# Context matmuls ahead of the first transposes, tile 1 transposed later, nine looked-up tables in tile 2

## The edit

Six of the eight context matmuls go ahead of the first transposes of tile 0, into the two `acc` banks in turn; ScalarE copies their results before anything else but the first `far` and the mask. The other two stay in chunk 3. In tile 0 the repeat of tile 1's rows goes behind step 6 of chunk 2, and the two halves of its transposes behind step 5 and step 6. Tile 2 looks up nine tables in place of six, so it gathers 30 fields in place of 33; a third pick and a third selection are placed for it in tile 1.

```diff
--- before.py
+++ after.py
@@ -51,10 +51,12 @@
 EXT = FIELDS + 1
 CTX, H1, H2 = 16, 512, 256
 HALF, CTX_PARTS = BATCH // 2, 2 * H1 // 128
+CTX_EARLY = 6
 Z_RING = 7
 
 
-HOT, HOT_LATER = 12, 6
+LOOKED_UP = [18, 12, 9, 6, 6, 6, 6, 6]
+HOT = 12
 
 SUM_AT = {(1, 5): 4, (1, 6): 4, (2, 1): 4, (2, 2): 4, (2, 5): 4, (2, 6): 4,
           (3, 1): 4, (3, 2): 4, (3, 3): 4, (3, 4): 3}
@@ -68,15 +70,15 @@
 LAST_H2_AT = [(3, 4), (3, 5)]
 LAST_Y_AT = (3, 6)
 
-PICK_AT = [(1, 2), (1, 3)]
+PICK_AT = [(1, 2), (1, 3), (1, 4)]
 HOT_AT = (0, 3)
-SELECT_AT = [(2, 0), (2, 1)]
+SELECT_AT = [(2, 0), (2, 1), (2, 2)]
 FIRST_SELECT_AT = [(0, 1), (0, 3), (0, 5), (1, 0)]
-REPEAT_AT = (2, 3)
-TURN_AT = [(2, 3), (2, 4)]
+REPEAT_AT = [(2, 6), (2, 3)]
+TURN_AT = [[(2, 5), (2, 6)], [(2, 3), (2, 4)]]
 DIAGONAL_AT = 1
 B_GROUPS = [1, 2, 4]
-CTX_AT = [3, 5]
+CTX_AT = [(3, 3), (3, 5)]
 EARLY_FIELDS = 34
 
 BLOCK = 10
@@ -97,7 +99,7 @@
 
     small = sum(is_small(table.shape[0]) for table in tables)
     banks = small // PER_BANK
-    assert small == banks * PER_BANK and HOT <= small
+    assert small == banks * PER_BANK == LOOKED_UP[0] and HOT == LOOKED_UP[1]
     lines = [table.shape[0] // BLOCK for table in tables[:small]]
 
     with ExitStack() as ctx:
@@ -230,7 +232,7 @@
 
         def looked_up(t):
 
-            return (small, HOT)[t] if t < 2 else HOT_LATER
+            return LOOKED_UP[t]
 
         def all_gathered(t):
 
@@ -468,10 +470,10 @@
                         if (q, s) == HOT_AT and t:
                             small_hot(t + 1)
                         select_at = SELECT_AT if t else FIRST_SELECT_AT
-                        if (q, s) in select_at:
+                        if (q, s) in select_at[:looked_up(t + 1) // PER_BANK]:
                             k = select_at.index((q, s))
                             small_select(t + 1, k, wide[k])
-                        if (q, s) == REPEAT_AT:
+                        if (q, s) == REPEAT_AT[t > 0]:
                             repeat(t + 1)
 
             small_setup()
@@ -529,10 +531,13 @@
 
             def keep_context(n):
 
+                bank = acc[n % 2] if n < CTX_EARLY else top_ps
                 act.wait_ge(ctx_done, n + 1)
-                nc.scalar.copy(ctx_h1[:, n // 2, n % 2 * HALF:(n % 2 + 1) * HALF], top_ps[:, 0:HALF]
+                nc.scalar.copy(ctx_h1[:, n // 2, n % 2 * HALF:(n % 2 + 1) * HALF], bank[:, 0:HALF]
                                ).then_inc(ctx_ready, 1)
 
+            for n in range(CTX_EARLY):
+                keep_context(n)
             act.wait_ge(bias_in, 16)
 
             nc.scalar.copy(y_sb[:, 0, 0:1], bt2_sb[0:1, 0:1]).then_inc(top_ready, 1)
@@ -585,9 +590,9 @@
                 if c:
                     keep_x1g(c - 1)
                     keep_g(c - 1)
-                if t == 0:
-                    keep_context(2 * q)
-                    keep_context(2 * q + 1)
+                if (t, q) == (0, 3):
+                    for n in range(CTX_EARLY, CTX_PARTS):
+                        keep_context(n)
                 if q == 0 and t >= 2:
                     keep_h1(t - 2)
                     keep_h2(t - 2)
@@ -654,6 +659,8 @@
                 pe.wait_ge(z_ready, STEPS * c + s + 1)
                 if s == 0:
                     wait(pe, x1g_ready, c - 1)
+                if c < 2 and s == 0:
+                    pe.wait_ge(ctx_ready, CTX_EARLY)
                 rows, slot = ROWS[s], s % Z_RING
                 for g in range(GROUPS):
                     last = nc.tensor.matmul(acc[c % 2][:, g * OUT:(g + 1) * OUT],
@@ -781,11 +788,11 @@
 
             def context(n):
 
+                bank = acc[n % 2] if n < CTX_EARLY else top_ps
                 if n == 0:
                     pe.wait_ge(ctx_in, 32)
-                    pe.wait_ge(small_rows, banks)
-                wait(pe, ctx_ready, n)
-                nc.tensor.matmul(top_ps[:, 0:HALF], wt1_ctx[:, n // 2 * 128:(n // 2 + 1) * 128],
+                wait(pe, ctx_ready, n - 1 if n < CTX_EARLY else n)
+                nc.tensor.matmul(bank[:, 0:HALF], wt1_ctx[:, n // 2 * 128:(n // 2 + 1) * 128],
                                  ctx_sb[:, n % 2 * HALF:(n % 2 + 1) * HALF],
                                  start=True, stop=True).then_inc(ctx_done, 1)
 
@@ -793,17 +800,17 @@
                 c = CHUNKS * t + q
                 for s in range(STEPS):
                     weigh(c, s)
-                    if t == 0 and s in CTX_AT:
-                        context(2 * q + CTX_AT.index(s))
+                    if t == 0 and (q, s) in CTX_AT:
+                        context(CTX_EARLY + CTX_AT.index((q, s)))
                     if s == 0:
                         if c:
                             pair_sums(c - 1)
                         turn_x(t, q)
                     if t + 1 < TILES:
-                        if (q, s) in PICK_AT and t:
+                        if t and (q, s) in PICK_AT[:looked_up(t + 1) // PER_BANK]:
                             pick_next(t + 1, PICK_AT.index((q, s)))
-                        if (q, s) in TURN_AT:
-                            turn_s(t + 1, TURN_AT.index((q, s)))
+                        if (q, s) in TURN_AT[t > 0]:
+                            turn_s(t + 1, TURN_AT[t > 0].index((q, s)))
                     last_layers(t, q, s)
 
             pe.wait_ge(hot_ready, 1)
@@ -811,6 +818,8 @@
             for k in range(banks):
                 pe.wait_ge(small_in[k], 16 * PER_BANK)
                 pick_blocks(0, k, first_banks[k])
+            for n in range(CTX_EARLY):
+                context(n)
             pe.wait_ge(ident_in, 16)
             pe.wait_ge(rows_repeated, 3)
             pe.wait_ge(small_rows, banks)
```

## The computation

```python
e = jnp.stack([tbl_f[ids[:, f]] for f in range(39)], axis=1)      # (1024, 39, 16)
for W in (W0, W1):                       # W0 (39*39, 128), W1 (39*128, 128)
    z = jnp.einsum('bmd,bnd->bdmn', e, Xi)                        # Xi is e, then the first result
    Xi = jnp.einsum('bdp,po->bod', z.reshape(B, 16, -1), W)
    res.append(Xi)
z = jnp.sum(jnp.concatenate(res, axis=1), axis=-1)                # (1024, 256)
h = jnp.concatenate([z, dense_ctx], axis=1)                       # (1024, 272)
h = jnp.maximum(h @ W_top1 + b_top1, 0.0)                         # 512
h = jnp.maximum(h @ W_top2 + b_top2, 0.0)                         # 256
y = h @ W_top3
```

## Baseline

| what | value |
|---|---|
| time, median of 3 runs | 450.75 us (449.23 to 451.27) |
| the profiled execution: time, span | 451.54 us, 449.7 us |
| TensorE matmul busy | 410.5 us, 91% of the span |
| GpSimd busy | 263.1 us, 58% |
| VectorE busy | 224.0 us, 50% |
| ScalarE busy | 138.7 us, 31% |
| mean granted TensorE clock | 0.973 |

### Profiler output for the unedited kernel

One profiled execution on the slowest core, in us unless ns is written; L12 is line 12 of the kernel. 1 busy time (PEld: TensorE's weight loads), 2 busy tenths in 40 slices (PEclk: granted clock), 3 DMA queues, 4 the chain that ended last, 5 costly groups with the idle time before them and its releaser, 6 DMA issues.

```text
span 449.7 us, 9910 instructions
## 1 busy us (share of the span) xinstructions
PE 410.5 (91%) x4132; PEld 389.0 (87%) x4132; DVE 224.0 (50%) x389; ACT 138.7 (31%) x254; POOL 263.1 (58%) x250
## 2 busy tenths in 40 slices
PE   0618799899799999999999999999999999999987
PEld 0517688799799999989999999999998999999976
DVE  0755946266445483448445654547353934544110
ACT  3020133542333324232233243333423232322321
POOL 6777778777787777777777777777772000000000
PEclk9957989999999999999999999999999999999989
DMA  5725689978267624664277506761474327440000
GB/s 164 182 63 147 196 234 276 268 215 238 72 182 224 192 63 124 218 188 132 53 222 226 161 10 197 222 202 41 133 218 155 111 64 238 151 150 1 1 1 0
DMA packets 46527, 66.72 MB, mean 148 GB/s; under 512 B 9540, under 2 KB 17712, under 8 KB 46355
## 3 DMA queue, kind: packets, MB, share of 16 engines
q1 hardware_dynamic: 38507, 63.91, 45.2%
q0 software_dynamic: 7872, 2.03, 4.0%
q10 hardware_dynamic: 104, 0.16, 0.2%
HBM read 12.39 MB, written 0.00 MB: 28 GB/s over the span
## 4 chain that ended last, share of the span: by engine, by line
PE 69%; POOL 19%; issue 7%; DMA 2%; DVE 2%; ACT 1%; DVEq 0%
PE acc L659 34%; POOL rows_sb L337 19%; PE top_ps L704 13%; PE wide L688 6%; PE top_ps L726 3%; PE wide L640 2%; PE xg_ps L704 2%; PE xg_ps L670 2%; PE wide L770 2%; DMA rows_sb<-in_tbl,ids_sb 1%; PE top_ps L717 1%; PE top_ps L716 1%; DVE h_sum L455 1%; ACT h_sb L571 1%; PE top_ps L735 1%
## 5 line engine op out<-in xcount | busy, mean ns | idle before, releaser
L337 POOL DMA_INDIRECT rows_sb<-in_tbl,ids_sb x246 | 262.9, 1069 | 77.1 <-issue 74.7
L659 PE MATMUL acc<-w_sb,z_sb 117*128 117x128 f32 (+1 forms) x1792 | 234.1, 279 | 1.7 <-DVE z_sb L438 1.5
L659 PEld LDWEIGHTS acc<-w_sb,z_sb 117*128 117x128 f32 (+1 forms) x1792 | 215.2, 193 | 10.4 <-issue 4.6
L438 DVE TENSOR_TENSOR z_sb<-b_sb,a_sb 117x512 f32<-117x512 f32 x192 | 128.5, 688 | 106.9 <-PE acc L659 92.4
L562 ACT COPY g_sb<-wide 128x320 f32<-128x320 f32 x124 | 74.4, 754 | 63.5 <-PE wide L688 62.1
L704 PE MATMUL top_ps<-g_sb,w_sb 128*128 128x128 f32 x546 | 72.2, 275 | 0.0
L704 PEld LDWEIGHTS top_ps<-g_sb,w_sb 128*128 128x128 f32 x546 | 66.5, 192 | 0.0
L555 ACT COPY x1g_sb<-acc 128x512 f32<-128x512 f32 x32 | 18.8, 588 | 73.7 <-PE acc L659 73.1
L688 PE MATMUL wide<-xd_sb,x1g_sb 32*128 32x80 f32 x1024 | 36.3, 278 | 2.8 <-issue 1.6
L688 PEld LDWEIGHTS wide<-xd_sb,x1g_sb 32*128 32x128 f32 x1024 | 31.5, 186 | 7.1 <-ACT x1g_sb L555 2.0
L438 DVE TENSOR_TENSOR z_sb<-s_sb,a_sb 78x512 f32<-78x512 f32 x32 | 22.1, 689 | 28.9 <-DMA a_sb<-s_sb 18.9
(11 more groups left out here) (72 smaller groups left out, 194.5 us busy)
## 6 DMA issues: line engine op xcount, KB each, us to landing
b_sb<-s_sb SPq DMA_DIRECT2D x192, 234.0 KB
a_sb<-s_sb SPq DMA_DIRECT2D x94, 78.0 KB
rows_sb<-in_tbl,ids_sb POOLq DMA_INDIRECT x246, 4.4
hot_ids_sb<-in_hot_ids SPq DMA_DIRECT2D x6, 384.0 KB
small_ids_sb<-in_small_ids SPq DMA_DIRECT2D x1, 1152.0 KB, 6.1
wt_sb<-in_wt SPq DMA_DIRECT2D x2, 512.0 KB
hot_ids_sb<-in_hot_ids SPq DMA_DIRECT2D x1, 768.0 KB
hot_tables<-in_tbl SPq DMA_DIRECT2D x8, 78.1 KB
```

The source lines that it names most:

```text
L337: nc.gpsimd.indirect_dma_start(rows_sb[:, u, f * DIM:(f + 1) * DIM], None, tables[f], bass.IndirectOffsetOnAxis(ap=ids_sb[:, t, f:f + 1], ...
L438: nc.vector.tensor_tensor(z_sb[0:rows, slot, :], shifted, a_sb[0:rows, q % 2, :], ALU.mult).then_inc(z_ready, 1)
L659: last = nc.tensor.matmul(acc[c % 2][:, g * OUT:(g + 1) * OUT], z_sb[0:rows, slot, g * 128:(g + 1) * 128], w0_sb[0:rows, s, :], start=(s = ...
```

## On the chip

New time over old: 1.0207, so slower.

The changed kernel took 459.9 us (median of 4 runs, 458.05 to 460.72) against 450.39 us before: a ratio of 1.0207, with a 95% interval of 1.0155 to 1.0259. It is 2% slower. The profiled execution took 460.72 us with a span of 458.9 us; that of before had 449.7 us, so the two traces differ by 9.2 us, and the medians by 9.5 us. The ratios of this document compare with runs of the kernel before that were taken beside each experiment; three of those 38, at 458.0 to 459.58 us, count as slow runs and are left out.

The account below looks back on a forecast made before the run. Tile 2's gathers were the bound, with a ceiling of 3.7 to 4 us; TensorE's 6.8 us of earlier readiness, less the start's delay, put the sum near or just under it: 3.2 us gained, 447.6 us, between 445.6 and 450.2.

Parts of the forecast that it names:

- TensorE's own chain: Up to tile 2's first transposes: the chain that must follow the earlier gathers; work taken off it makes TensorE ready earlier.
- the four context matmuls of chunks 1 and 2: Tile 0: taking these out of the chunks gives 4.2 us, at 1.06 us each; chunk 0's two are worth nothing.
- ScalarE's copies: Copies of tile 1, no longer held back behind a context copy: about 1 us more gained.
- 2.8 us early at tile 2: TensorE would be ready 6.8 us earlier than before, some 2.8 us before tile 2's gathered rows, before the start's cost.
- The start: Six context matmuls from near 24.5 us to 33 to 35 us would delay chunk 0 by 2 to 3.5 us.
- slow weighing in chunk 0: The thinner chunk 0 of tile 0 at a lower clock: up to 1 us more; 3 us in the slower case.
- a slower time of about 453 us: Case of half clock through all six matmuls and again in chunk 0; chance of over 0.5% slower: 0.07.
- Three gathers fewer: Tile 2: its repeat and first transposes come 3.7 to 4 us earlier, with gathers 1.24 us apart.
- the ceiling of the gain: At tile 2's first transposes: earlier gathers allow at most 3.7 to 4 us of gain.

## Review

### Why the prediction was wrong

The forecast was 447.6 us, 3.2 us faster; measured were 459.9 us against 450.39 us. The main cause of the loss: six context matmuls ahead of the first transposes delay the start by 5.85 us; with it SyncE's issue behind the largest weights of the last layers moves from 69.54 to 76.14 us, takes 10.73 us in place of 8.31, and SyncE is held until 88.17 us, so the loads of tile 1's first chunk leave at 88.29 us in place of 80.28. TensorE, which has won back all but 1.46 us of the delay by the end of chunk 2, then waits 5.06 us for them and works at half clock (granted 0.50) behind the wait. The context part alone, moved without the rest, made 458.0 us (ratio 1.0179); the change without it made 451.08 us (ratio 1.0008). And the changed kernel with nothing altered but those weights, issued at about 20 us in place of behind tile 0's last chunk, took 450.34 us (ratio 1.0013), with the first transposes still at 38.14 us. With only the start mended, by issuing the context loads earlier, it took 453.56 us: the full loss needs both the late start and SyncE's hold, and either edit takes most of it away.

- The step that failed most: that TensorE's own chain is all that must follow the gathers, so that work taken off it is time won. The forecast gave 4.2 us for the four context matmuls of chunks 1 and 2, about 1 us for ScalarE's copies, and had TensorE 2.8 us early at tile 2. The work was in fact saved (from 5.85 us late to 1.46 us, 4.39 us of the 5.2), but no time came of it, because between chunk 3 and tile 1 there is a third chain, SyncE's, to which the forecast gave no term. In the kernel before it was free at 79.31 us, 1 us before it issued the loads at 80.28 us, and the first product from them was done some 3 us before TensorE weighed it (an estimate from the trace): beyond that an earlier TensorE could only meet it. The sharpest evidence is the run with the context loads issued ahead of the later tiles' ids: the first transposes were only 0.8 us late, six context matmuls were gone from the chunks, TensorE waited 3.23 us for tile 1's products, and the kernel took 453.56 us, still 0.6% slower.
- The start was mis-sized. The forecast let the six begin near 24.5 us and end near 33 to 35 us, which at its 2.1 us for one at half clock needs the clock back on the way, for 2 to 3.5 us of delay. No run shows a start at 24.5 us. The context load landed at 27.00 us, all six ran at 0.50 (10.60 us in all), and the first transposes, at 0.50 too, were 5.85 us late. The forecast had named a start some 6 us late, with slow weighing in chunk 0, as the way to a slower time of about 453 us; but the late start alone is not the loss, as the run with only the weights issued early shows (450.34 us).
- Half clock behind a wait at this place was not in the sum; the forecast allowed for slow weighing in chunk 0 alone. From the pair sums of chunk 2 (the 32 matmuls that close a chunk) to those of tile 1's chunk 0 the changed kernel lost 9.65 us against the kernel before: 5.06 us are the wait, and the remaining 4.59 us come with the clock of 0.50 up to about 106 us (from the pair sums of chunk 3 to the next ones it took 11.36 us; before, 7.88 us). The Trainium skill, page "TensorE: Matmul & The Clock Gate", section "HAM oscillation — how this bites in real kernels", tells of a loop in which the engine comes out of each DMA wait at the lower clock; the trace agrees for this one wait, with 0.60 over the wait and 0.50 behind it.
- Three gathers fewer: they landed earlier, as forecast, but no time came of it. With the context part undone the repeat of tile 2 began at 114.86 us in place of 118.08 us, 3.2 us earlier (3.7 to 4 us were forecast). The selections, now three, then held TensorE for 1.58 us in the execution profiled, with half clock behind it, and the time did not move (451.08 us). In the changed kernel the repeat at 122.74 us had no wait for the gathers, so what the forecast took for the ceiling of the gain never bound.
- Part of what the forecast aimed at exists: with both the context loads and the weights early the kernel took 448.15 us (ratio 0.9941, interval 0.9910 to 0.9971), and tile 2's first transposes began at 117.25 us in place of 119.08 us, 1.83 us earlier, about half of the 3.7 to 4 us.

Not tried apart: the order on SyncE's queue and the DMA traffic of the 3.6 MB; the edit that moved the weights takes away both. The traces split the delay, though. With the weights early tile 1's loads were issued 8.47 us earlier than in the changed kernel (79.82 against 88.29 us) and then took 4.36 us to the first product in place of 7.82 us. So the held issue is the larger part, 8.47 of 11.93 us, and the slower way from issue to product 3.46 us; that this second part is the traffic is not shown.

### What to carry to other kernels

Before work is taken off the busy engine, look for every chain that meets it at the next border, the queue that issues its loads included; here one that was free only 1 us ahead of its use turned the saved work into a wait. A wait can cost more than its length, when the engine comes out of it at half clock: here 5.06 us became 9.65. An idle gap on an engine is free only if the work's inputs are there when it opens and what follows the gap does not have to wait for the end of that work.

### What the runs showed of the hardware

- TensorE was busy without a gap from 27.00 us through the six context matmuls (17 rows deep) to 37.53 us, and the granted clock stayed at 0.50, its lower level of 1.2 GHz, the whole time and into the transposes behind. The forecast's end of the six near 33 to 35 us needed the clock back on the way.
- At 0.50 a context matmul took 1.76 us (10.53 us from the start of the six to the next matmul), against 1.06 us from its start to the next matmul (61.38 to 62.44 us) in chunk 1 of the kernel before, at full clock: 1.66 times as long, where the forecast had put 2.1 us.
- Executions of one kernel differ in the clock they are granted: of the kernel before, one of 448.53 us had a mean clock of 0.981 and one of 455.12 us 0.966. The traces show two places where it differs between these kernels though the work is the same. Behind the same wait of 1.77 us near the end the same 78 matmuls took 10.57 us in the profiled execution of the kernel before (0.57 from 432 to 436 us), and 8.95 us in that with both loads early, at full clock. Chunk 1 of tile 0, from pair sums to pair sums, took 11.03 us in the changed kernel and 7.88 us in it with the weights early.
- One issue on SyncE was held for 8.31 to 13.43 us behind the largest weight load (2.6 MB by its shape), in every profiled execution, wherever that load stood.
